# One attention tile added to the output per turn instead of eight per block; factors and row numbers ahead of the scatter passes; maxima ahead of the query/key bias

**Trace summary.** How to read it: one execution, slowest core, us unless ns; L and a number is a source line. 1 busy time by engine, 2 the same in 40 slices (tenths; PEclk the granted TensorE clock), 3 DMA queues, 4 the chain that set the end, 5 groups by cost and what they waited for, 6 DMA issues and landing times.

```text
span 1423.4 us, 43162 instructions
## 1 busy us (share of the span) xinstructions
PE 1320.7 (93%) x15410; PEld 1232.8 (87%) x15411; DVE 1116.5 (78%) x2172; ACT 1061.4 (75%) x3381; POOL 854.2 (60%) x998
## 2 busy tenths in 40 slices
PE   6746999999999999999999999999999999999994
PEld 6735999998999899988999899998999899998993
DVE  7696877878779777877779777877779777877783
ACT  4644777877778687877778687877778687877782
POOL 6302666666666666666666666666666666666663
PEclk9967999999999999999999999999999999999997
DMA  9653322353225422352225422352224422342224
GB/s 335 213 175 109 72 40 37 68 101 44 40 37 108 61 41 40 64 99 41 41 38 106 63 39 39 66 100 41 41 37 103 67 37 38 67 71 40 42 39 52
DMA packets 81180, 102.86 MB, mean 72 GB/s; under 512 B 7800, under 2 KB 74880, under 8 KB 81024
## 3 DMA queue, kind: packets, MB, share of 16 engines
q0 software_dynamic: 51344, 58.88, 28.8%
q1 hardware_dynamic: 29808, 43.61, 9.4%
HBM read 52.06 MB, written 58.79 MB: 78 GB/s over the span
## 4 chain that ended last, share of the span: by engine, by line
PE 52%; DMA 11%; issue 9%; ACT 9%; DVE 5%; POOL 5%; POOLq 1%; DVEq 0%; ACTq 0%
PE hidden_ps L1128 17%; PE ffn_ps L1185 11%; PE attn_ps L1028 8%; ACT scratch L590 6%; DMA out_dram<-xn_all 6%; PE scores_ps L1170 4%; PE scores_ps L1213 4%; POOL out_dram L417 3%; DMA out_dram<-side,places_first 2%; DMA out_dram<-side,places_second 2%; PE scores_ps L1028 2%; PE scores_ps L1192 2%; DVE nmax L913 2%; PE scores_ps L1200 1%; PE scores_ps L1120 1%
## 5 line engine op out<-in xcount | busy, mean ns | idle before, releaser
L590 ACT ACTIVATE scratch<-scores_ps,nmax 128x64 f32<-128x64 f32 x1024 | 304.7, 328 | 46.9 <-DVE nmax L913 46.9
L1128 PE MATMUL hidden_ps<-gTh,w1h 128*128 128x256 f32 x1024 | 307.7, 301 | 5.9 <-ACT hh L557 3.3
L1128 PE MATMUL hidden_ps<-gTl,w1h 128*128 128x256 f32 x1024 | 291.8, 285 | 0.0
L1185 PE MATMUL ffn_ps<-w2h,hh 128*128 128x256 f32 x1024 | 291.0, 284 | 0.8 <-DVE w2l L800 0.5
L1128 PE MATMUL hidden_ps<-gTh,w1l 128*128 128x256 f32 x1024 | 291.2, 284 | 0.0
L1185 PE MATMUL ffn_ps<-w2l,hh 128*128 128x256 f32 x1024 | 285.2, 278 | 0.0
L1185 PE MATMUL ffn_ps<-w2h,hl 128*128 128x256 f32 x1024 | 284.7, 278 | 0.0
L417 POOL DMA_INDIRECT out_dram<-side,places_second x128 | 225.8, 1764 | 35.8 <-issue 32.8
L417 POOL DMA_INDIRECT out_dram<-side,places_first x128 | 203.7, 1592 | 61.4 <-issue 52.9
L590 ACT ACTIVATION_READ_ACCUMULATOR scratch<-scores_ps,nmax 128x1 f32 x1024 | 226.1, 221 | 0.0
L1128 PEld LDWEIGHTS hidden_ps<-gTh,w1h 128*128 128x128 f32 x1024 | 198.7, 194 | 13.1 <-ACT hh L557 9.3
(11 more groups left out here) (223 smaller groups left out, 3094.0 us busy)
## 6 DMA issues: line engine op xcount, KB each, us to landing
raw<-in_L_ffn_W_dram SPq DMA_DIRECT2D x32, 512.0 KB, 4.2
normed_rows<-xn_all SPq DMA_DIRECT2D x16, 516.0 KB, 8.8
xn_all<-in_L_attn_x_dram SPq DMA_DIRECT2D x16, 512.0 KB, 8.6
out_dram<-xn_all POOLq DMA_DIRECT2D x7, 1024.0 KB, 9.8
xg<-normed_rows,toks POOLq DMA_INDIRECT x128
out_dram<-side,places_first POOLq DMA_INDIRECT x128
out_dram<-side,places_second POOLq DMA_INDIRECT x128, 3.9
out_dram<-xn_all POOLq DMA_DIRECT2D x1, 896.0 KB, 9.0
```

The source lines that it names most:

```text
L590: ex = nc.scalar.activation(e_sb[:, jj * DC + ag % DC, ag // DC, :], S[:, jj, ag * P:ag * P + WIN], ACT.Exp, bias=nmax[:, u:u + 1], accum_ ...
L1128: return MM(HB[:, q % 2, (f % 2) * UNIT:(f % 2 + 1) * UNIT], (w1h, w1l, w1h)[k][:, c, f * P:(f + 1) * P], (gTh, gTh, gTl)[k][:, c, :], sta ...
L1185: last = MM(FM[:, n * D:(n + 1) * D], h[:, c, rows], w[:, c, :], start=(n == 0 and c == 0 and k == 0), stop=(n == US - 1 and c == FCH - 1 ...
```

**Timings so far.**

| | before |
|---|---|
| time, median of 3 (range) | 1426.64 us (1425.39 to 1430.2) |
| profiled execution: time / span | 1425.1 us / 1423.4 us |
| mean granted TensorE clock | 0.969 of full speed |
| PE busy | 1320.7 us, 93% of the span |
| DVE busy | 1116.5 us, 78% |
| ACT busy | 1061.4 us, 75% |
| POOL busy | 854.2 us, 60% |
| DMA `out_dram<-xn_all` in the chain that ended last | 6% of the span |

**Reference program.**

```python
def attention(x):                       # 16 heads of 16, causal window of 64 keys
    q, k, v = heads(x @ wq + bq), heads(x @ wk + bk), heads(x @ wv + bv)
    q, k = rmsnorm(q, qn_w), rmsnorm(k, kn_w)
    scores = masked(q @ k.T / sqrt(16)) + log(fitness)[..., None]   # one number per query row
    return merge(softmax(scores) @ v) @ wo + bo

def experts(x):                         # 8 experts, each token goes to its top 2
    topk_vals, topk_idx = top_k(x @ Wr.T, 2)
    sort_idx = argsort(topk_idx.reshape(-1))
    rev, sw = sort_idx // 2, softmax(topk_vals).reshape(-1)[sort_idx]
    chunks = x[rev].reshape(8, 2048, 256)             # equal chunks of the sorted rows
    eo = gelu(chunks @ W1) @ W2
    return zeros.at[rev].add(eo.reshape(-1, 256) * sw[:, None])

out = x + attention(xn) + experts(xn)
```

**Change tried.** GpSimd adds one attention tile in every turn (tile i-1 in turn i) and waits for it ahead of `add_rows(0)`; the row numbers of the gather two turns ahead are copied before the scaling of queries and keys, the factors before `add_rows(0)`, and the gather comes right after `add_rows(0)`. The first scatter pass now waits for both multiplied copies of the expert rows (`y_evicted`) instead of the first. VectorE takes the maxima before it adds the query/key bias. TensorE does 5 instead of 8 of the last 12 first-layer products ahead of the value product.

```diff
@@ sync
-            sp.wait_ge(s["attn_added"], 16 * (NE + 1))
+            sp.wait_ge(s["attn_added"], 16 * NT)
@@ gpsimd
-            def add_attention(first_tile, tiles):
-                nc.gpsimd.dma_start(ot[:, bass.ds(first_tile, tiles), :], xn_all[:, bass.ds(first_tile, tiles), 0:D],
+            def add_attention(t):
+                nc.gpsimd.dma_start(ot[:, bass.ds(t, 1), :], xn_all[:, bass.ds(t, 1), 0:D],
                                     accum_op=ALU.add).then_inc(s["attn_added"], 16)
...
-            def turn(i, done=None, first=False, ahead=2):
+            def turn(i, first=False, ahead=2):
                 wait("s_ps", i + 1)
                 nc.gpsimd.tensor_copy(kT[:, :, 0:WIN], kT[:, :, P:P + WIN]).then_inc(s["khalo_ready"], 1)
                 if ahead >= 1:
                     squares(i + 1)
                 if not first:
                     wait("second_added", i * (16 * US))
                 next_places(i, 1, "second_free")
-                if done is not None:
+                if not first:
                     wait("acc_done", i + 1)
-                    add_attention(*done)
+                    add_attention(i - 1)
+                if ahead >= 2:
+                    next_toks(i + 2)
                 if ahead >= 1:
                     rms_norm(i + 1)
                 if ahead >= 2:
                     stage(i + 2)
-                def rows_two_ahead():
-                    wait("y_evicted", i + 2)
-                    if ahead >= 1:
-                        factors(i + 1)
-                    if ahead >= 2:
-                        next_toks(i + 2)
-                        wait("gT_ps", i + 2)
-                        wait("factor_ready", i + 2)
-                        gather(i + 2)
-
-                if done is not None:
-                    first_tile, tiles = done
-                    rows_two_ahead()
-                    wait("attn_added", 16 * NE if ahead == 0 else first_tile * (16 // UE) + 16)
+                wait("y_evicted", i + 2)
+                if ahead >= 1:
+                    factors(i + 1)
+                if not first:
+                    wait("attn_added", i * 16)
                 wait("first_free", i + 1)
-                wait("first_evicted", i + 1)
                 add_rows(0, "first_added")
-                if done is None:
-                    rows_two_ahead()
+                if ahead >= 2:
+                    wait("gT_ps", i + 2)
+                    wait("factor_ready", i + 2)
+                    gather(i + 2)
                 wait("first_added", (i + 1) * (16 * US))
                 if ahead >= 1:
                     next_places(i + 1, 0, "first_free")
                 wait("second_free", i + 1)
                 add_rows(1, "second_added")

             turn(0, first=True)
-            with pool.Fori(1, UE) as i:
-                turn(i)
-            with pool.Fori(1, NE - 1) as e:
-                turn(e * UE, done=((e - 1) * UE, UE))
-                with pool.Fori(1, UE) as j:
-                    turn(e * UE + j)
-            turn(NT - UE, done=(NT - 2 * UE, UE))
-            with pool.Fori(NT - UE + 1, NT - 2) as i:
+            with pool.Fori(1, NT - 2) as i:
                 turn(i)
             turn(NT - 2, ahead=1)
-            turn(NT - 1, done=(NT - UE, UE - 1), ahead=0)
+            turn(NT - 1, ahead=0)
             wait("second_added", NT * (16 * US))
             wait("acc_done", NT + 1)
-            add_attention(NT - 1, 1)
+            add_attention(NT - 1)
@@ vector, turn
                 merge_blocks(i)
+                maxima(i)
                 if ahead >= 1:
                     bias_qk(i + 1)
-                maxima(i)
...
-                expert_rows(i, 0, "first_free", "first_evicted")
-                expert_rows(i, 1, "second_free", "y_evicted")
+                expert_rows(i, 0, "first_free")
+                expert_rows(i, 1, "second_free").then_inc(s["y_evicted"], 1)
@@ tensor
+            V_AT = 5
...
-                    hidden(i + 1, 3, 0, HIDDEN * 2 // 3)
+                    hidden(i + 1, 3, 0, V_AT)
                     pe.wait_ge(s["at_ready"], i + 1)
                     project_v(i + 1)
-                    hidden(i + 1, 3, HIDDEN * 2 // 3, HIDDEN)
+                    hidden(i + 1, 3, V_AT, HIDDEN)
```

More of the change, by code:

```diff
@@ L211, in attention_and_experts @@
             exp_done pT_ps pT_low pT_high rlw_ready l_ps l_kept pv_ps at_ready aTh_ready aT_ready o_ps acc_done
-            xg_loaded gT_ps gTh_ready gT_ready h_ps h_evicted h_split y_ps first_evicted y_evicted
+            xg_loaded gT_ps gTh_ready gT_ready h_ps h_evicted h_split y_ps y_evicted
             toks_ready first_free second_free factor_ready out_begun first_added second_added attn_added""".split()
@@ L913, in maxima, with expert_rows @@
                 V.tensor_reduce(nmax[:, :], blocks[:, :, 0:WIN], AX.X, ALU.max, negate=True).then_inc(s["max_ready"], 1)
-            def expert_rows(u, which, name, done):
+            def expert_rows(u, which, name):
                 dve.wait_ge(s["y_ps"], u + 1)
@@ L918, in expert_rows @@
                 dve.wait_ge(s[name], u + 1)
-                V.tensor_tensor(yab[:, which, :, :], FM[:, :].rearrange("p (n d) -> p n d", n=US),
-                                factor[:, which * US:(which + 1) * US].unsqueeze(2).to_broadcast([P, US, D]), ALU.mult).then_inc(s[done], 1)
+                return V.tensor_tensor(yab[:, which, :, :], FM[:, :].rearrange("p (n d) -> p n d", n=US),
+                                       factor[:, which * US:(which + 1) * US].unsqueeze(2).to_broadcast([P, US, D]), ALU.mult)
             def in_window(half):
```

**Predicted.** TensorE was taken to limit most turns, and the large attention add to delay one turn per block. 1426.6 - 35 (seven blocks) - 5 (last turn) = 1387 us, range 1374 to 1401.

**Effect.** New time over old: 0.9925, so faster.

The changed kernel takes 1418.26 us, the median of four executions; the kernel before took 1427.6 us beside it. The forecast was 1387 us. The ratio is 0.9925, 95% interval 0.99 to 0.9949. One of the four executions took 2565.91 us and is left out of the ratio, though not of that median; the other three took 1414.02, 1416.32 and 1420.19 us. The profiled execution took 1420.19 us, its span is 1418.4 us at a mean granted clock of 0.969, as before.

A forecast was written before the change was run, and what follows sets the result against it.

The forecast's parts named there:

- the 40 forecast: Whole kernel: the small adds save 35 us over seven blocks and 5 us in the last turn.
- The large add: Attention add of eight tiles, once per block: about 5 of the 6.45 us a block loses, 7 x 5 = 35 us.
- its whole 10.96 us: Block's attention add of eight tiles: said to hold the first scatter pass for 10.96 us, making GpSimd late and TensorE wait.
- The end: Last turn: first scatter pass waits 8.18 us for the last large add; ending that wait gains an estimated 5 us.
- The strongest way to the other side: Small add late every turn, GpSimd the limit: 1 us more in each of 63 turns, about 1450 us; chance of slower 0.04.
- In most turns TensorE is the limit.: Most turns: the chain of waits runs through TensorE's matmuls alone, with scores starting 19.31 us apart.
- I count both as nothing.: Every turn: maxima ahead of the bias gain nothing; the earlier value product costs or gives a tenth of a us.
- a tenth of a us per turn: TensorE's earlier value product: may cost or give this much in each turn, counted as nothing.

**Why the prediction was right in its direction and 31 us too low.**

The main cause: small adds in place of the eight-tile DMA were worth 32 us, near the 40 forecast, but the two side edits, which the prediction counted as nothing, gave back about 21 of them. These are VectorE's row maxima ahead of the query/key bias, and 5 instead of 8 first-layer products ahead of TensorE's value product. With GpSimd's part alone the kernel took 1398.2 us (ratio to the kernel before 0.9775); with the maxima ahead of the bias as well 1407.9 (0.984); with 5 products ahead of the value product instead 1404.9 (0.9815); with both, the change as made, the ratio is 0.9925.

**The large add (forecast 7 x 5 us).** Right in mechanism, too large in size. A block is eight turns; the large add went out in its first turn and lengthened the second. Without the side edits the second turns of blocks 2 to 8 fell from 164.2 to 135.2 us in all, 4.1 us each, so 5 us was 0.9 us too much, 6 us in all. The prediction took its 5 us from one block, and that was the dearest: its second turn took 24.20 us, 4.9 more than an ordinary one, where the seven lie between 22.05 and 24.20. Nor did the add hold the first scatter pass for its whole 10.96 us: GpSimd had other work meanwhile and stood idle for 4.31 us ahead of that pass (timeline of GpSimd, kernel before; start, duration; idle before, releaser).

```profile
788.69 1.63 POOL L417 DMA_INDIRECT out_dram<-side,places_first  x1 [4.31 <-issue]
```

**The end (forecast 5 us, from the last turn's wait for the last large add).** Right: from the last scores to the end 32.7 us became 28.3.

**The strongest way to the other side, the small add landing late in every turn.** It did not happen. Between 300 and 1300 us of the changed kernel's trace GpSimd waited for it three times, 3.5 us together, and with GpSimd's part alone ordinary turns, those away from the ends of a block, took 19.31 us as before.

**"In most turns TensorE is the limit."** Wrong. The kernel before with nothing but the maxima first had ordinary turns of 19.19 and 18.99 us. A chain that runs through matmuls alone shows that nothing ended later, not that the turn cannot be shorter; in other turns of the kernel before the chain went from the maxima (`nmax`) through exponentials (`scratch`) and GELU (`hf`) back to TensorE, and took the same 19.31 us, from scores at 691.13 to scores at 710.44:

```profile
694.60 1.23 DVE nmax L913
695.85 3.37 ACT scratch L590 x22
...
702.48 0.60 ACT hf L556
...
710.44 1.17 PE scores_ps L1170 x32
```

Two chains of one length were read as one.

**"I count both as nothing."** The prediction put the earlier maxima and the earlier value product at nothing, the first because a turn limited by TensorE gains nothing from earlier exponentials. This is the step that failed, and it failed for both edits: singly they cost about 9 us (0.9775 to 0.984) and 6 us (0.9775 to 0.9815), together 21.

*The maxima ahead of the bias.* The bias starts one reduction later, and so do GpSimd's squares of the biased rows, which before ran while VectorE read the scores from PSUM. Now they run beside VectorE's splits. In the turn that ends a block these are the splits of the next expert's weights. Timeline of that turn in the kernel before, and then in the changed kernel (`sq` the squares, `w1l` the pair of splits, `ss` the sum of squares, `log_ms` its logarithm):

```profile
752.71 1.04 POOL L376 TENSOR_TENSOR sq<-qkb 128x512 f32<-128x512 f32 x1 [0.26 <-DVE qkb L754]
...
754.27 2.35 DVE L800 TENSOR_TENSOR w1l<-raw,w1h 128x1024 fp32r<-128x1024 f32 x2
...
757.14 0.68 DVE L758 TENSOR_REDUCE ss<-sq 128x32 f32<-128x512 f32 x1
757.86 0.32 ACT L570 ACTIVATE log_ms<-ss,eps 128x32 f32<-128x32 f32 x1 [0.19 <-DVE ss L758]
```

```profile
758.56 0.68 DVE L793 TENSOR_TENSOR hl<-hf,hh 128x512 fp32r<-128x512 f32 x1
758.73 1.41 POOL L376 TENSOR_TENSOR sq<-qkb 128x512 f32<-128x512 f32 x1 [2.08 <-DVE qkb L741]
759.16 3.20 DVE L787 TENSOR_TENSOR w1l<-raw,w1h 128x1024 fp32r<-128x1024 f32 x2
...
762.88 0.67 DVE L745 TENSOR_REDUCE ss<-sq 128x32 f32<-128x512 f32 x1
763.59 0.32 ACT L557 ACTIVATE log_ms<-ss,eps 128x32 f32<-128x32 f32 x1 [1.03 <-DVE ss L745]
```

The squares took 1.41 us instead of 1.04 and the pair of splits 3.20 instead of 2.35. The sum of squares begins 3.72 us after the splits instead of 2.87. ScalarE does the logarithm of that sum in the middle of its exponentials and stands 1.03 us waiting for it instead of 0.19, so the exponentials, the GELU and TensorE come later too, and the turn takes 21.3 instead of 20.65 us. That the squares do it was shown by cutting them to 16 of 512 columns in the kernel with 8 products and the maxima first: 2.37 us for the pair, 20.60 us for the turn where it had taken 21.43, and 0.8% of the kernel's time. The Trainium skill says so too (SBUF — State Buffer, "SBUF: two separate sides"): VectorE with two SBUF inputs and a GpSimd operation that reads SBUF take one shared pair of ports under an exclusive lock, and the one that starts first makes the other wait. The trace agrees: the squares, begun inside a VectorE operation with two SBUF inputs (`hl`), took 0.37 us longer, and the pair of splits, also with two SBUF inputs and begun inside the squares, 0.85 us longer, all of it in the first of the two (2.06 and 1.21 us). The maxima, which the squares ran beside before, read PSUM.

In ordinary turns the earlier maxima were worth 0.1 to 0.3 us with GpSimd's old order, and nothing with the new one: with 8 products 19.42 or 19.23 us, against 19.31 with the bias first. Two things are seen to come later there. The first is the weighting of the exponentials. Mean time of one of the two copies of the softmax sums that stand between the halves of VectorE's weighting (group by line; busy us, mean ns), in the kernel before with the maxima first and then in the changed kernel:

```profile
L937 DVE COPY rlw<-rl 64x256 f32<-64x256 f32 x110 | 32.8, 298 | 3.6
```

```profile
L924 DVE COPY rlw<-rl 64x256 f32<-64x256 f32 x110 | 43.3, 393 | 3.6
```

With the new order the first of the two copies takes about 0.53 us instead of 0.28, beginning some 0.7 us after GpSimd starts to issue the first scatter pass, and the second half of the weighting ends about 0.2 us later; the product of weights and values then starts on that wait, but only 0.06 us later (with 8 products). Whether the issue slows the copy is not shown: copies that fell into other parts of such an issue, in the kernel before among others, took 0.28 to 0.29 us. The second is VectorE's first operation on that product, which begins 1.58 us after it instead of 1.21 (last section). With the gather of the routed rows held back this was 1.20 us again, but the product itself came 0.1 us later and ordinary turns gained only about 0.06 us (1402.0 us, ratio 0.9827 against 0.984). Why the gain in ordinary turns is gone stays open to that extent.

*Five products ahead of the value product.* An ordinary turn of the changed kernel, from the product of weights and values to the value product:

```profile
710.00 1.15 PE L1201 MATMUL scores_ps<-scratch,v 64*32 64x128 f32 x64
710.89 1.02 POOL L398 DMA_INDIRECT xg<-normed_rows,toks  x1 [0.30 <-issue]
711.58 0.69 DVE L934 TENSOR_TENSOR lT<-scores_ps,lT 128x512 f32<-128x512 f32 x1 [1.13 <-PE scores_ps L1201]
712.31 0.43 DVE L937 TENSOR_TENSOR at<-lT 128x256 f32<-128x256 f32 x1
712.79 0.39 PE L1015 MATMUL scores_ps<-wqkvh,xTh 128*128 128x256 f32 x1 [0.24 <-DVE at L937]
```

TensorE reaches the value product and stands 0.24 us, waiting for VectorE's attention rows (`at`). The value product starts 17.2 or 17.0 us after the scores, hardly earlier than in the kernel before with 8 products ahead of it (17.2), and three products that filled the wait now stand behind it. Putting the 8 back made ordinary turns 0.2 us shorter and the kernel about 12 us faster (0.9925 to 0.984). The prediction's "a tenth of a us per turn" assumed that the attention rows would be ready; the two other edits had made them later: VectorE's first operation on the product of weights and values began 1.21 us after it in the kernel before, 1.37 with GpSimd's part alone and 1.58 in the changed kernel. The 5 products on the kernel before, without those edits, were not timed.

**What to carry to other kernels.**

Moving one operation on an engine also moves what waits for it on another engine: look at what will then run beside what, and not only at whether the chain gets shorter, above all where VectorE and GpSimd both work on SBUF. Edits that each look like nothing should be timed singly: here the earlier maxima gained 0.5% on the kernel before and cost 0.7% beside GpSimd's new order, with which they were bundled. Filler work ahead of a wait is worth as much as the wait is long, so its amount must be set again after anything that moves that wait.

**What the runs showed of the hardware that was not expected.**

The product of weights and values (64 matmuls) is the same in all the kernels, but VectorE's first operation on it begins later when GpSimd issues an indirect gather near the product's end. With the gather issued 1.2 us or more after the product's first matmul this operation starts 1.21 us after that matmul (ordinary turns of the kernel before); at 1.1 us it starts after 1.37 (GpSimd's part alone); at 0.9 us, as in the changed kernel, after 1.58, in 52 of 63 turns. With the gather held back to 1.6 us it was 1.20 again. The gather's time is not all of it: in the first turns of blocks, with 8 products and the maxima first, a gather at 1.2 us went with 1.39. In ordinary turns TensorE's next operation starts on time, 1.08 or 1.09 us after that first matmul in all the kernels; what delays VectorE is open.
